# First graph layer: x times both weight halves during the counting of the edges, windows of 20 targets, loads issued together

**Profile.** One profiled execution on the slowest core, in us unless ns is written; L12 is line 12 of the kernel. 1 busy time (PEld: TensorE's weight loads), 2 busy tenths in 40 slices (PEclk: granted clock), 3 DMA queues, 4 the chain that ended last, 5 costly groups with the idle time before them and its releaser, 6 DMA issues. The chain is left out here.

```text
span 1539.6 us, 21085 instructions
## 1 busy us (share of the span) xinstructions
PE 1234.2 (80%) x6052; PEld 1027.0 (67%) x6053; DVE 812.6 (53%) x1623; ACT 633.4 (41%) x1178; POOL 247.1 (16%) x292
## 2 busy tenths in 40 slices
PE   0157768994559998999999999617999999975993
PEld 0012227883548887898888888515898997865872
DVE  5999965446644555645543555572234242132665
ACT  1068953113245666856644666542112021011441
POOL 4930001105220101101100100050300000010222
PEclk9999999996569999999999999857999999985997
DMA  7000010001163544646343535360000010033885
GB/s 289 31 0 0 0 55 34 0 0 42 42 228 109 176 162 169 215 140 205 130 150 109 170 120 177 128 190 21 2 28 28 1 42 0 1 128 115 269 279 178
DMA packets 73789, 160.17 MB, mean 104 GB/s; under 512 B 4991, under 2 KB 5130, under 8 KB 73478
## 3 DMA queue, kind: packets, MB, share of 16 engines
q1 hardware_dynamic: 64870, 133.73, 24.5%
q0 software_dynamic: 6560, 21.50, 5.1%
q10 hardware_dynamic: 2304, 4.20, 0.7%
HBM read 128.33 MB, written 31.08 MB: 104 GB/s over the span
## 5 line engine op out<-in xcount | busy, mean ns | idle before, releaser
L1550 DVE TENSOR_TENSOR ffn_w_low<-ffn_w_raw,ffn_w_high 128x512 fp32r<-128x512 f32 x264 | 168.3, 685 | 69.7 <-ACT ffn_w_high L1545 69.7
L1545 ACT CAST ffn_w_high<-ffn_w_raw 128x512 fp32r<-128x512 f32 x264 | 150.7, 620 | 107.8 <-PE ffn_ps_y L1706 80.5
L1670 DVE TENSOR_TENSOR ffn_hidden_low<-ffn_hidden,ffn_hidden_high 128x512 fp32r<-128x512 f32 x128 | 88.6, 693 | 184.0 <-ACT ffn_hidden_high L1626 184.0
L1722 PE MATMUL ffn_ps_hidden<-ffn_x_high,ffn_w_high 128*128 128x352 f32 (+4 forms) x512 | 166.0, 324 | 19.7 <-issue 15.4
L1723 PE MATMUL ffn_ps_hidden<-ffn_x_low,ffn_w_high 128*128 128x352 f32 (+4 forms) x512 | 164.6, 321 | 0.0
L1724 PE MATMUL ffn_ps_hidden<-ffn_x_high,ffn_w_low 128*128 128x352 f32 (+4 forms) x512 | 164.6, 321 | 0.0
L336 PE MATMUL adjacency_ps_window<-adjacency_onehot_place,adjacency_onehot_low 128*128 128x320 bf16 x324 | 101.0, 467 | 70.1 <-DVE adjacency_onehot_place L286 69.6
L336 PEld LDWEIGHTS adjacency_ps_window<-adjacency_onehot_place,adjacency_onehot_low 128*128 128x128 bf16 x324 | 35.0, 130 | 135.7 <-DVE adjacency_onehot_place L286 117.0
L1622 ACT ACTIVATE ffn_hidden<-ffn_ps_hidden,ffn_b_t 128x512 f32<-128x512 f32 x128 | 88.2, 689 | 78.0 <-PE ffn_ps_hidden L1724 77.1
L1722 PEld LDWEIGHTS ffn_ps_hidden<-ffn_x_high,ffn_w_high 128*128 128x128 f32 x512 | 98.4, 192 | 25.5 <-issue 19.9
L1706 PE MATMUL ffn_ps_y<-ffn_w_high,ffn_hidden_high 128*128 128x512 f32 x384 | 111.3, 398 | 0.0
(11 more groups left out here) (322 smaller groups left out, 2411.5 us busy)
## 6 DMA issues: line engine op xcount, KB each, us to landing
ffn_w_raw<-in_L_ffn_W SPq DMA_DIRECT2D x68, 1024.0 KB, 7.2
c_w<-in_L_ffn_expert_w SPq DMA_DIRECT2D x16, 1024.0 KB, 7.8
unit_rows<-ffn_y SPq DMA_DIRECT2D x8, 1024.0 KB, 4.8
unit_rows<-adjacency_zero_rows SPq DMA_DIRECT2D x28, 256.0 KB, 3.2
c_bias<-in_L_ffn_expert_b SPq DMA_DIRECT2D x1, 4096.0 KB, 17.3
expert_rows<-experts_y ACTq DMA_DIRECT2D x16, 256.0 KB, 5.6
count_rows<-counted_edge_counts SPq DMA_DIRECT2D x1, 3280.0 KB, 9.8
layer_w_raw<-in_L_gnn_Ws_neigh SPq DMA_DIRECT2D x12, 256.0 KB, 3.0
```

What stands on the lines that cost most here:

```text
L1545: act.copy(high[:, k, :], raw[u][:, k, :]).then_inc(w_high, 1)
L1550: dve.tensor_tensor(low[:, k, :], raw[u][:, k, :], high[:, k, :].bitcast(F32), ALU.subtract).then_inc(w_low, 1)
L1670: dve.tensor_tensor(hl[:, m, :], hid[:, m, :], hh[:, m, :].bitcast(F32), ALU.subtract).then_inc(h_low, 1)
L1722: pe.matmul(out, w1h[:, k, cols], xh[:, k, 0:width], start=(k == 0), stop=False)
```

**Starting point.**

| what | us |
|---|---|
| time, median of 3 runs (lowest, highest) | 1536.6 (1535.82, 1538.2) |
| profiled execution: its own time; span of its trace | 1541.4; 1539.6 |
| first one-hot of the counting, last window added | 47.5, 218.3 |
| `sage_layer`: first work on TensorE, last tile finished | 227.1, 355.7 |
| busy over the span: PE, DVE, ACT, POOL | 1234.2, 812.6, 633.4, 247.1 |
| busy from 40 to 201 us: PE, DVE, ACT, POOL | 89.4, 149.3, 105.3, 49.8 |
| mean granted clock of TensorE over the span, share of full speed | 0.915 |
| granted clock from 40 to 201 us; from 222 to 374 us | 1.00; 0.92 |

**Task.**

```python
def _L0_gnn_ref(x, w, edge_index):
    src, dst = (edge_index[0], edge_index[1])
    msgs = x[src]
    summed = jax.ops.segment_sum(msgs, dst, num_segments=x.shape[0])
    deg = jax.ops.segment_sum(jnp.ones_like(dst, dtype=x.dtype), dst, num_segments=x.shape[0])
    neighbor_mean = summed / jnp.maximum(deg, 1.0)[:, None]
    message = jnp.concatenate([x, neighbor_mean], axis=-1)
    weighted = jnp.einsum('of,nf->no', w, message)
    return jax.nn.relu(weighted)
...
x = x + _L0_gnn_ref(_layernorm(x, axis=-1), L0_gnn_w, edge_index)
x = x + _L0_ffn_ref(...)    # two of eight experts for each node
x = x + _L1_gnn_ref(...)    # three graph layers
x = x + _L1_ffn_ref(...)    # one of sixteen experts
```

**Modification.**

`load_nodes`, `build_adjacency` and `sage_layer` are replaced by one function, `first_layer`, in two stages. In the first, the loads of the edges, of x and of w are issued one after the other at the start; GpSimd clears the table and the rows of zeros; VectorE prepares the places of the edges, takes the statistics of x and, with TensorE and ScalarE, turns and cuts w. The second stage counts the edges in an unrolled loop. Beside the count of each group TensorE does three of the 24 products of one tile: x's tile (normalized by ScalarE) times the neighbours' weight half (z) in four groups, times the node's own half in four more. Behind the counting, each tile of targets is counts times z (20 matmuls), scaled by the inverse degree and added to the own part. WIN goes from 32 to 20, so a window has 200 columns. ScalarE makes two of four low one-hots of a group and VectorE two, before three and one. The diff, cut to its core:

```diff
-WIN = 32
+WIN = 20
...
-def build_adjacency(nc, c, src, dst, counts, crowded, y_rows, x, h, w, natural):
...
+def first_layer(nc, c, x_rows, src, dst, w, nodes, counts, crowded, y_rows, count_rows, inverse):
+
+
+    NP = NT * WIN
+    ON_ACT = CH // 2
+    STEP = (NG - 1) // NT
+    assert STEP >= 2 * KD and ON_ACT >= 1
...
-            dve.tensor_scalar(hot_low[:, u, CH - 1, :], count_low[:], minus_low[:, CH - 1, bass.ds(g, 1)], 0.0,
-                              ALU.add, ALU.is_equal)
+            for ch in range(ON_ACT, CH):
+                dve.tensor_scalar(hot_low[:, u, ch, :], count_low[:], minus_low[:, ch, bass.ds(g, 1)], 0.0,
+                                  ALU.add, ALU.is_equal)
             for ch in range(CH):
                 last = dve.tensor_scalar(hot_place[:, u, ch, :], count_place[:], place_t[:, ch, bass.ds(g, 1)],
                                          None, ALU.is_equal)
...
-            for ch in range(CH - 1):
+            for ch in range(ON_ACT):
                 last = act.activation(distance[:, u, ch, :], count_low[:], ACT.Abs, bias=minus_low[:, ch, bass.ds(g, 1)])
             last.then_inc(apart, 1)
             act.wait_ge(apart, before + g + 1)
-            act.activation(hot_low[:, u, 0:CH - 1, :], distance[:, u, 0:CH - 1, :], ACT.Relu, bias=1.0, scale=-1.0).then_inc(hot_l, 1)
+            act.activation(hot_low[:, u, 0:ON_ACT, :], distance[:, u, :, :], ACT.Relu, bias=1.0, scale=-1.0).then_inc(hot_l, 1)
...
-                def fold(source, at):
-
-                    half = D // 2
-                    pool.tensor_tensor(squares[:, :, 0:half], source[:, :, 0:half], source[:, :, half:D], ALU.add).then_inc(normed, 1)
-                    while half > 1:
...
-                pool.tensor_tensor(h[:], x[:], mean[:].unsqueeze(2).to_broadcast(whole), ALU.subtract).then_inc(normed, 1)
-                pool.wait_ge(normed, folds + 2)
-                pool.tensor_tensor(squares[:], h[:], h[:], ALU.mult).then_inc(normed, 1)
...
-            for part, h in enumerate((self.high, self.low)):
-                last = pe.matmul(self.ps_sum[u][:], self.count_tile[u][:, j, :], h[:, j, :],
-                                 start=(j == 0 and part == 0), stop=(j == NT - 1 and part == 1))
...
-    def pe_tile(self, pe, c, n, u, rests, more):
-        pe.wait_ge(self.low_h, n + 2)
-        pe.wait_ge(self.finished, n + 1)
-        self.products(pe, u, self.ht_high[u], self.ht_low[u], 0, True, False)
-        pe.wait_ge(self.mean, n + 3)
-        pe.wait_ge(self.low_m, n + 1)
-        for k in range(KD):
-            last = pe.transpose(self.ps_m[:, k, :], self.mean_tile[u][:, k * P:(k + 1) * P], c["ident"][:])
-        last.then_inc(self.turned_m, 1)
-        if more:
-            self.pe_gather(pe, c, n + 1, 1 - u, rests)
-        pe.wait_ge(self.low_m, n + 2)
...
+                    full = (NG - 1) * GE
+                    sp.wait_ge(filled, 1)
+                    sp.dma_start(edge_src[0:NG - 1, :], src[0:full].rearrange("(g e) -> g e", e=GE)).then_inc(edges_in, 16)
+                    sp.dma_start(edge_src[NG - 1:NG, 0:TAIL], src[full:E_ALL].rearrange("(g e) -> g e", g=1)).then_inc(edges_in, 16)
+                    sp.dma_start(edge_dst[0:NG - 1, :], dst[0:full].rearrange("(g e) -> g e", e=GE)).then_inc(edges_in, 16)
+                    sp.dma_start(edge_dst[NG - 1:NG, 0:TAIL], dst[full:E_ALL].rearrange("(g e) -> g e", g=1)).then_inc(edges_in, 16)
+                    sp.dma_start(edge_dst[NG - 1:NG, TAIL:GE], dst[E_ALL - (GE - TAIL):E_ALL].rearrange("(g e) -> g e", g=1)).then_inc(edges_in, 16)
+                    sp.dma_start(nodes[:, 0:NT - 1, :], by_tile(x_rows[0:(NT - 1) * P, :])).then_inc(x_in, 16)
+                    sp.wait_ge(measured, 1)
+                    sp.dma_start(nodes[0:LAST, NT - 1, :], x_rows[(NT - 1) * P:N, :]).then_inc(x_in, 16)
+                    sp.dma_start(natural[:], w.rearrange("(o p) f -> p o f", p=P)).then_inc(w_in, 16)
...
+                    pool.memset(zeros[:], 0.0).then_inc(zeroed, 1)
+                    pool.memset(counts[:], 0.0).then_inc(added, 1)
+                    pool.wait_ge(filled, 6)
+                    pool.wait_ge(measured, 2)
...
+                    for k in range(2 * KD):
+                        act.wait_ge(on_pe, k + 1)
+                        act.copy(w_high[:, k, :], ps_s[k % 2][:]).then_inc(cut_high, 1)
...
+                    dve.wait_ge(x_in, 32)
+                    for t in range(NT):
+                        dve.bn_stats(stats[:, t, :], nodes[:, t, :]).then_inc(measured, 1)
+                    for t in range(NT):
+                        dve.wait_ge(measured, NT + 2)
+                        dve.bn_aggr(mean_var[:, t, :], stats[:, t, :]).then_inc(measured, 1)
+                    for k in range(2 * KD):
+                        dve.wait_ge(cut_high, k + 1)
+                        dve.tensor_tensor(w_low[:, k, :], ps_s[k % 2][:], w_high[:, k, :].bitcast(F32), ALU.subtract).then_inc(cut_low, 1)
...
+                    norm(0)
+                    norm(1)
+                    low_onehots(act, 0, 0, 0)
+                    low_onehots(act, 1, 1, 0)
+                    cut_h(0)
+                    for g in range(STEP * NT + 1):
+                        t, m = divmod(g, STEP)
+                        if g + 2 < NG:
+                            act.wait_ge(counted, g + 1)
+                            low_onehots(act, g + 2, g % 2, 0)
+                        if m == 0 and t >= 1:
+                            take_self(t - 1)
+                        if m == 1 and t + 2 < NT:
+                            norm(t + 2)
+                        if m == KD and t < NT:
+                            cut_z(t)
+                        if m == KD + 1 and t + 1 < NT:
+                            cut_h(t + 1)
+                    for g in range(STEP * NT + 1, NG - 2):
+                        act.wait_ge(counted, g + 1)
...
+                    onehots(dve, 0, 0)
+                    cut_h(0)
+                    for g in range(NG):
+                        t, m = divmod(g, STEP)
+                        start = base_of(dve, g)
+                        if g + 1 < NG:
+                            onehots(dve, g + 1, (g + 1) % 2)
+                        add_window(dve, g, g % 2, g, start)
+                        if m == KD + 1 and t < NT:
+                            cut_z(t)
+                        if m == KD + 2 and t + 1 < NT:
+                            cut_h(t + 1)
...
+                    def third(out, t, k, half):
+                        at = KD * half + k
+                        pe.matmul(out, ht_high[t % 2][:, k, :], w_high[:, at, :], start=(k == 0), stop=False)
+                        pe.matmul(out, ht_high[t % 2][:, k, :], w_low[:, at, :], start=False, stop=False)
+                        return pe.matmul(out, ht_low[t % 2][:, k, :], w_high[:, at, :], start=False, stop=(k == KD - 1))
...
+                    turn(0)
+                    for g in range(NG):
+                        multiply(pe, g, g % 2, 0)
+                        t, m = divmod(g, STEP)
+                        if t >= NT:
+                            continue
+                        if m < KD:
+                            z_part(t, m)
+                        elif m < 2 * KD:
+                            self_part(t, m - KD)
+                        if m == KD and t + 1 < NT:
+                            turn(t + 1)
...
+                    def add_sources(t):
+                        if t >= 1:
+                            dve.wait_ge(degreed, t)
+                        dve.tensor_reduce(partial[:], counts[:, :, t * P:(t + 1) * P].rearrange("p s d -> p d s"), AX.X,
+                                          ALU.add).then_inc(partial_ready, 1)
+
+                    add_sources(0)
+                    for t in range(NT):
+                        dve.wait_ge(degreed, t + 1)
+                        dve.tensor_scalar(degree[:], ps_degree[:, t:t + 1], 1.0, None, ALU.max).then_inc(divided, 1)
+                        if t + 1 < NT:
+                            add_sources(t + 1)
+                        dve.wait_ge(divided, 2 * t + 1)
+                        dve.reciprocal(inverse[:, t:t + 1], degree[:]).then_inc(divided, 1)
+                        dve.wait_ge(summed, t + 1)
+                        dve.wait_ge(divided, 2 * t + 2)
+                        dve.scalar_tensor_tensor(own[:, t, :], ps_o[t % 2][:], inverse[:, t:t + 1], own[:, t, :],
+                                                 ALU.mult, ALU.add).then_inc(joined, 1)
+                        dve.wait_ge(joined, t + 1)
+                        dve.scalar_tensor_tensor(nodes[:, t, :], own[:, t, :], 0.0, nodes[:, t, :], ALU.max, ALU.add).then_inc(finished, 1)
+
+                @block.tensor
...
+                        pe.wait_ge(partial_ready, t + 1)
+                        pe.matmul(ps_degree[:, t:t + 1], partial[:], c["ones"][:, 0:1], start=True, stop=True).then_inc(degreed, 1)
```

(179 more changed lines are left out.)

487 lines of the change are left out of this document (111 added, 376 removed).

**Forecast.** First layer bound in turn by a VectorE chain, VectorE in the counting, TensorE behind it. Minus 84, minus 32 and plus 6 give minus 110 us, less a little for code fetch and waits: 1432 us, range 1408 to 1462.

**After the run.** Run time went down by 8.1%.

| | before | after |
|---|---|---|
| time, median of 4 runs (lowest, highest), us | 1536.21 (1532.82, 1538.2) | 1412.79 (1410.35, 1414.27) |
| ratio, 95% interval | 1 | 0.9189 (0.9163 to 0.9214) |
| profiled execution: its own time; span, us | 1541.4; 1539.6 | 1411.73; 1410.0 |

What follows compares the result with a forecast made beforehand.

Steps and rivals of the forecast that it cites:

- the counting: First layer's edge count: VectorE-bound before; 1.7 us a group for TensorE or VectorE, 138 us in all, minus 32 us.
- The stretch behind the counting: First layer after the count, paced by TensorE: 20 matmuls a tile left, about 4.6 us; 137 to about 53 us, minus 84.
- the front: Ahead of the count: loads some 11 us sooner, but x's statistics and weight cuts added; start near 54 us, plus 6.
- a deduction that was hardly needed: Whole kernel: a little taken off the minus 110 us for fetching unrolled code and waits between engines.
- The spacing of 0.22 us a matmul: TensorE after the count: some 0.22 us a matmul, from 10.8 us a tile with 44 matmuls of 512 columns and 8 transposes.
- The final pass on VectorE: Per tile after the count: VectorE's two passes of 0.7 us fit beside TensorE's matmuls, as does its 2.4 us sum.
- The 35 us put down to GpSimd: Count in the kernel before: some 35 us of its 170 us held to be VectorE operations stretched while GpSimd works.
- The way to 10,000 us: Count: a group spanning over 20 targets would force 62 further passes, about 10,000 us; slower given 0.02.

**Why the forecast held, and why it was 19 us too high.**

**The main cause.** 240 matmuls of 512 columns, the products of x with the two weight halves, now run while VectorE sets the pace of the counting, and no longer behind it. With these products alone put back behind the counting, the changed kernel took 1474.1 us instead of 1412.8 us: 61 of the 123 us. The counting, in which TensorE does three more such matmuls a group, hardly got longer by them: with them and their cuts taken out it still took 123.1 us against 125.5 us. The algebra saves little work by itself: 44 matmuls of 512 columns a tile before and after.

**The second cause.** GpSimd no longer normalizes x beside the counting. In the kernel before, with only that left out, the counting took 139.0 us instead of 170.9 us and the whole 42 us less.

**The third cause.** The windows have 20 targets; with 32 again the changed kernel took 18.4 us more, and its counting 19.1 us.

61, 42 and 18 us make 121 of the 123.4 us. That they add up so well is luck, since the rest cancels. The stretch behind the counting lost 20.6 us more, because it is 116.8 us long with the products back in it and was 137.4 us: in the kernel before 19.9 us passed from the last window added to the first product with the counts (turning and cutting the weights among other things), in the changed kernel 4.5 us. In return the front took on 14.6 us (it grew by 5.3 us, although without GpSimd's normalization it alone is 9.3 us shorter), and the counting 5.6 us (125.5 us, where 170.9 less 31.9 and 19.1 would be 119.9).

**The miss in one sum.** The forecast was 19 us too high: 13.4 us in the counting (minus 45.4 us where its sum had minus 32), about 5 us in a deduction that was hardly needed, 0.7 us in front, 2.6 us in the rest of the kernel, less 3.3 us that the stretch behind the counting took more than forecast.

**The stretch behind the counting, forecast 137 to 53 us.** Measured 137.4 to 56.7 us. The spacing of 0.22 us a matmul, taken from the tile pace before, was right once the granted clock was 1.00 (0.23 us). Missed was its start: after 4.6 us of standstill of TensorE at the change of stages the granted clock was 0.53 for 7 us, and some 14 matmuls started 0.43 us apart, together about 3 us more (14 times 0.20 us). The final pass on VectorE, forecast at 0.7 us, took 1.04 us (median); beside TensorE's 4.8 us a tile it did not matter.

**The counting, forecast 171 to 138 us.** Measured 170.9 to 125.5 us; this term was mis-sized by 12 us, the largest miss. The forecast took 1.7 us a group for TensorE and for VectorE, as much as VectorE had needed with windows of 32, and so gave the smaller windows nothing; they were worth the 19.1 us above. VectorE needed 1.32 us, and 1.92 us in two groups of eight with a cut, so 1.47 us on average ((6 times 1.32 + 2 times 1.92) / 8), 119 us for 81, and some 6 us to start. TensorE needed less still: four count matmuls of 200 columns take 0.52 us together where four of 320 columns took 1.25 us before, and the three products start 0.22 to 0.32 us apart behind them. The 35 us put down to GpSimd were 32. The forecast gave the new split of the one-hots, two and two, no gain, but with three of the four low one-hots on ScalarE the counting took 140.2 us, since ScalarE has x's tiles to do as well.

**The front, forecast plus 6 us.** Measured plus 5.3 us, but one term of it was not named. VectorE began 13.6 us sooner, then lost 9.9 us behind GpSimd's clearing of the table (10.27 us for an operation of 0.36 us), and had 18.5 us to do between the places of the edges and the first one-hot: the statistics of x, 6.8 us, the cuts of the weights with their waits, about 9 us, and the rest of the stage. That alone would be 14.8 us more. The same operations on the edges took 9.4 us less, as GpSimd no longer normalized x beside them (the longest 3.24 us instead of 8.77 us).

**The small deduction for code fetch and waits.** From its sum of minus 110 us the forecast took back about 5 us for fetching the unrolled code and for waits between engines. Between 60 and 178 us VectorE lost only 0.9 us to "issue" and 0.4 us to TensorE. Some 3 us of waits did come in the first 6 us of the counting, 2.5 us of them for ScalarE's first cut of x.

**The way to 10,000 us.** The forecast named a group of over 20 targets, which would repeat the counting for further windows. The trace has 324 one-hots of the place, four for each of 81 groups, so one pass only, as argued from 33 edges a target.

**The unchanged rest.** It took 8.9 us less in the profile after, and was not forecast. Across all traces here it takes 1169.7 to 1183.9 us, with the one trace of the kernel before at the top, so no effect is shown in it; between the medians the gain is 123.4 us, not the 129.6 us of the spans.

**What to carry to other kernels.**

Find the stage in which one engine sets the pace and another stands idle, and move work of the idle engine there from a stage where it sets the pace. What it costs is what it puts on the first engine: here 20 cuts of 0.7 us on VectorE, with which the counting took 125.5 us, against 114.6 us with matmuls whose results nobody uses in place of the products and no cuts. What it earns is all of its time behind, here 60 us. Cost pipelined matmuls by the distance of their starts, not by their mean duration. And when VectorE's operations show a mean far above their median (376 against 297 ns before, and one of 8848 ns), look at what GpSimd does at those moments before making VectorE's work smaller.

**What the runs showed of the hardware beyond what was expected.**

In these runs a TensorE with little to do ran its matmuls slower, also where the profile's granted clock reads 1.00. With the products taken out of the counting, so that TensorE had four short matmuls in each 1.5 us, a count matmul of 200 columns took 374 ns and its weight load 132 ns (medians), and four of them 0.85 us; with the products or with filler matmuls (whose results nobody uses) beside them 249 and 98 ns, and four 0.52 us. The starts lie 0.16 us apart in the one case ((0.85 - 0.37) / 3) and 0.09 us in the other, near 200 columns at 1.2 and at 2.4 GHz (0.167 and 0.083 us). With 320 columns it is 474 ns in the kernel before and 299 ns in the changed kernel with windows of 32:

```profile
L336 PE MATMUL adjacency_ps_window<-adjacency_onehot_place,adjacency_onehot_low x324: 427/474/474, 48.6 to 217.2; 128*128 128x320 bf16 x162
...
L320 PE MATMUL adjacency_ps_window<-adjacency_onehot_place,adjacency_onehot_low x324: 299/299/474, 57.3 to 198.6; 128*128 128x320 bf16 x162
```

The granted clock of the profile does not show it: it is 1.00 in the stretches with the slow matmuls, and 0.99 from 60 to 178 us in the changed kernel, with the fast ones. With the products behind the counting, the first of them, of 512 columns, started 0.43 us apart (178.37, 178.79, 179.22 us) under a granted clock of 1.00 from 178 to 184 us; that is the distance which the changed kernel had at 0.53. That the clock is the cause is likely by these distances, but was not shown.

The Trainium skill, page "TensorE: Matmul & The Clock Gate", section "Single matmul latency", gives (398 + N) / 2.4 ns for a warm and (219 + N) / 1.2 ns for a cold array. Estimates by it are 249 and 349 ns for 200 columns, 299 and 449 ns for 320. The measured 249 and 299 ns agree with the warm ones, the 374 and 474 ns lie 25 ns above the cold ones. The Trainium skill, page "TensorE: Matmul & The Clock Gate", section "Seeing it yourself", warns that the recorded clock events have been seen to be unreliable.

It mattered here for the pace of an engine that was not TensorE. The filler matmuls brought the counting from 123.1 down to 114.6 us. Without them VectorE stood still for up to 0.6 us behind an addition; that it did so because the count came late to its queue fits the timeline, but only the effect of the filler was tested.
